# Degree count of a graph layer: three one-hots of nine on GpSimd

### What is the reference?

```python
loop = jnp.arange(N)
src, dst = jnp.concatenate([edge_index[0], loop]), jnp.concatenate([edge_index[1], loop])
deg = jax.ops.segment_sum(jnp.ones_like(src, dtype=x.dtype), dst, num_segments=N)
dinv = jax.lax.rsqrt(jnp.maximum(deg, 1e-12))
coef = (dinv[src] * dinv[dst])[:, None]
xw = x @ Wg
gcn = jax.ops.segment_sum(xw[src] * coef, dst, num_segments=N) + bg
Q = jax.nn.relu(x @ Wq + bq)
V = x @ Wv + bv
out = _former(Q, V) + gcn + V          # _former: attention by cos and sin moments
out = jax.nn.relu(_layer_norm(out, gamma, beta))
return _layernorm(x + out)
```

### Which lines change?

GpSimd makes three of the nine modulo one-hots of a bin, DVE three and ACT three staircases. TensorE waits for all three engines before it uses a bin, and GpSimd waits, as the others do, until the buffer is free.

```diff
-    GROUP, STAIRS = 9, 4
+    GROUP, STAIRS = 9, 3
     HOTS = GROUP - STAIRS
+    DVE_HOTS = 3
...
         @block.gpsimd
+            pool.sem_inc(s["hots_ready"], LEAD)
...
+            pool.wait_ge(s["columns_ready"], 1)
+            for b in range(3 * HIST_TILES):
+                pool.wait_ge(s["bins_used"], freed(b, 2))
+                for c in range(DVE_HOTS, HOTS):
+                    last = pool.tensor_scalar(mod_hot[b % 2][:, c, :], iota_bf[:, :], column(dst_mod, b * GROUP + c), None,
+                                              ALU.is_equal)
+                last.then_inc(s["hots_ready"], 1)
...
         (VectorE)
-                for c in range(HOTS):
+                for c in range(DVE_HOTS):
                     last = dve.tensor_scalar(mod_hot[half][:, c, :], iota_bf[:, :], column(dst_mod, c0 + c), None,
                                              ALU.is_equal)
...
         (TensorE)
                 pe.wait_ge(s["bins_ready"], done(b))
                 pe.wait_ge(s["stairs_ready"], done(b))
+                pe.wait_ge(s["hots_ready"], done(b))
```

More of the change, by code:

```diff
@@ L237, in build_layer @@
             "edges_turned", "edges_kept", "limits_ready", "limits_turned", "ranges_ready",
-            "ranges_turned", "schedule_ready", "dst_staged", "bins_used", "bins_ready", "g_x_split",
+            "ranges_turned", "schedule_ready", "dst_staged", "bins_used", "bins_ready", "hots_ready", "g_x_split",
             "degrees_summed", "dinv_ready", "chunk_hot",
```

### What does the profiler show before the change?

One profiled execution on the slowest core, in us unless ns is written; L12 is line 12 of the kernel. 1 busy time (PEld: TensorE's weight loads), 2 busy tenths in 40 slices (PEclk: granted clock), 3 DMA queues, 4 the chain that ended last, 5 costly groups with the idle time before them and its releaser, 6 DMA issues.

```text
span 1729.2 us, 24840 instructions
## 1 busy us (share of the span) xinstructions
PE 1544.8 (89%) x7715; PEld 1029.9 (60%) x7715; DVE 1113.1 (64%) x3259; ACT 624.3 (36%) x1419; POOL 916.0 (53%) x1019
## 2 busy tenths in 40 slices
PE   5788865799999999968999989999799999999995
PEld 4566643465565555535665655655577776777774
DVE  6999655355555555545555555555578887878886
ACT  5999775112121111112222222222233333333433
POOL 1000000666666666665766746766566666666661
PEclk8999987899999999988999989999899999999998
DMA  6444466788898898976888858888688988888893
GB/s 221 141 151 161 173 245 250 252 283 292 290 311 291 290 300 282 303 253 202 258 261 255 261 185 267 274 263 270 214 257 276 287 280 276 283 282 286 275 288 119
DMA packets 179573, 436.98 MB, mean 253 GB/s; under 512 B 24558, under 2 KB 26218, under 8 KB 179432
## 3 DMA queue, kind: packets, MB, share of 16 engines
q0 software_dynamic: 71120, 236.74, 44.4%
q1 hardware_dynamic: 87180, 160.05, 27.5%
q10 hardware_dynamic: 21132, 38.50, 5.8%
HBM read 357.97 MB, written 77.23 MB: 252 GB/s over the span
## 4 chain that ended last, share of the span: by engine, by line
PE 42%; DVE 8%; issue 6%; ACT 2%; another core or an unknown queue 1%; DMA 1%; DVEq 0%; ACTq 0%; POOL 0%
PE bank L1234 9%; PE bank L1236 9%; PE bank L1235 9%; PE bank L1333 7%; PE bank L1335 6%; DVE one_hot L958 2%; PE bank L1477 1%; PE bank L1275 1%; ACT operands L717 1%; DVE stage L1176 1%; DVE stage L1167 1%; DVE stage L1165 1%; DVE stage L1179 1%; PE bank L1416 1%
## 5 line engine op out<-in xcount | busy, mean ns | idle before, releaser
L522 POOL DMA_INDIRECT gathered<-scaled_g,index_slots x882 | 876.7, 994 | 465.7 <-PE bank L1335 227.0
L1234 PE MATMUL bank<-weights,operands 128*128 128x512 f32 x784 | 408.9, 522 | 14.0 <-issue 11.0
L1333 PE MATMUL bank<-gathered,one_hot 128*128 128x512 f16 x882 | 348.1, 395 | 55.0 <-issue 31.0
L958 DVE TENSOR_SCALAR one_hot<-tile_nodes,dst_slots,gathered 128x128 bf16<-128x128 f32 x882 | 277.6, 356 | 160.3 <-DMA gathered<-scaled_g,index_slots 93.3
L1335 PE MATMUL bank<-gathered,one_hot 128*128 128x512 f16 x882 | 339.2, 385 | 0.0
L1235 PE MATMUL bank<-weights,operands 128*128 128x512 f32 x784 | 312.8, 399 | 0.0
L1236 PE MATMUL bank<-weights,operands 128*128 128x512 f32 x784 | 311.2, 397 | 0.0
L1333 PEld LDWEIGHTS bank<-gathered,one_hot 128*128 128x128 bf16 x882 | 84.8, 96 | 272.8 <-issue 220.3
L1234 PE MATMUL bank<-operands 128*128 128x512 f32 x392 | 199.5, 509 | 0.0
L1234 PEld LDWEIGHTS bank<-weights,operands 128*128 128x128 f32 x784 | 150.1, 191 | 80.5 <-issue 12.2
L1088 DVE TENSOR_TENSOR operands<-nodes,operands 128x512 fp32r<-128x512 f32 x98 | 67.8, 692 | 167.8 <-issue 96.1
(11 more groups left out here) (217 smaller groups left out, 2248.3 us busy)
## 6 DMA issues: line engine op xcount, KB each, us to landing
turned_x<-operands SPq DMA_DIRECT2D x49, 512.0 KB, 3.5
operands<-turned_x SPq DMA_DIRECT2D x49, 512.0 KB
stage<-values SPq DMA_DIRECT2D x98, 256.0 KB
stage<-in_x SPq DMA_DIRECT2D x96, 256.0 KB, 2.9
gathered<-scaled_g,index_slots POOLq DMA_INDIRECT x882
scaled_g<-pairs SPq DMA_DIRECT2D x49, 260.0 KB, 2.1
pairs<-scaled_g SPq DMA_DIRECT2D x49, 260.0 KB
values<-stage ACTq DMA_DIRECT2D x49, 256.0 KB
```

Of the source, the lines that this page charges most:

```text
L522: pool.indirect_dma_start(out=plain(row_ring[k % RING]), out_offset=None, in_=table, in_offset=bass.IndirectOffsetOnAxis(ap=index_slots[:, ...
L958: dve.tensor_scalar(one_hot[:, k % HOT, :], tile_nodes[:, seq % 2, :], column(dst_slots, seq % 2 * PER_TILE + k), scale_of(row), ALU.is_eq ...
L1234: pe.matmul(out_ap, a_hi, b_hi, start=start and n == 0, stop=False, skip_group_check=True)
L1333: pe.matmul(gcn_banks[seq % 2][:, :], one_hot[:, k % HOT, :], hi, start=k == 0, stop=False, skip_group_check=True)
```

### How long did it take before?

| what | value |
|---|---|
| median of three runs | 1735.7 us (1735.36 to 1735.89) |
| profiled execution | 1731.41 us, span 1729.2 us |
| PE busy | 1544.8 us (89%) |
| DVE busy | 1113.1 us (64%) |
| ACT busy | 624.3 us (36%) |
| POOL busy | 916.0 us (53%) |
| mean granted TensorE clock | 0.961 of full speed |

### What did the forecast say?

ACT and DVE were taken to bound the degree count together; relieving both gains about 0.85 us a tile, 26 us over 31 tiles, half lost to GpSimd beside DVE: 13 us less than before, 1723 us, range 1703 to 1772.

### What happened to the run time?

New time over old: 1.0265, so slower.

The kernel takes 1781.7 us (median of 8 runs, 1775.9 to 1782.9) against 1735.5 us before: a ratio of 1.0265, 95% interval 1.0253 to 1.0277, or 46 us more. In the traces 41 of the 46 us are there when the count ends. The bin products run from 25.1 to 188.5 us before and from 25.6 to 230.1 us after, so 31 tiles take 163.4 us and then 204.5 us: 5.27 us a tile, and 6.60 us. The first gather starts 40.6 us later (306.7 and 347.3 us). The last 5 us come in the stages behind it, whose code is the same in both kernels. One line of products (L1413, now L1424) starts for the last time at 1007.8 us before and at 1050.3 after, 42.5 us later, and another (L1477, now L1488) for the first time at 1249.5 and 1295.3, 45.8 later. So some 3 of the 5 us arise between these two; why is open.

A forecast was written before the change was run, and what follows sets the result against it.

The forecast's parts named there:

- Its picture of the stage before: Degree count, first 31 tiles: ACT and DVE full together at about 5.1 us a tile, both falling near 4.1 us.
- Nine are 2.6 us, well inside a tile: Degree count: GpSimd's nine one-hots a tile, priced at an affine select's 292 ns each, take 2.6 us.
- half of the gain: Degree count: of 26 us gained over 31 tiles, half is lost to GpSimd and DVE using SBUF side by side.
- The rival: Degree count: GpSimd and DVE alternate whole instructions; tile 1.8 (division) + 1.6 (one-hots) + 2.6 (GpSimd) = 6.0 us; 1764 us; slower 0.41.

### Why was the prediction wrong?

It forecast 1723 us, faster, and the kernel takes 1781.7 us, slower, also outside its range of 1703 to 1772 us. Its picture of the stage before held: VectorE and ScalarE were full together, and both did fall. VectorE was busy 148 of 160 us in the count before and 132 of 200 us after, ScalarE 152 and 132. What failed was the new third engine.

**The main cause: three one-hots of nine, which is nine a tile, are more than GpSimd can make in a tile's time.** It was busy for 99.8 of 100 us in the middle of the count, with 756 ns an instruction. Nine a tile set a tile of 6.60 us, where it was 5.27 us; 31 tiles give 41 of the 46 us. (Neighbouring records overlap a little: 99.8 us for 135 instructions are 0.74 us each.) The first two points below are its parts, each with the size that the runs gave it.

- **The cost of the instruction was mis-sized.** The step was: "Nine are 2.6 us, well inside a tile", from an affine select of 128 elements that took 292 ns. With VectorE's one-hots left out, the one-hot with a per-partition scalar has a median of 601 ns; nine are 5.2 to 5.4 us, twice the term, and about the 5.27 us of a tile before. So there was nothing to gain at three of nine even with GpSimd undisturbed. An affine select of the same width was no price for it: each column beyond 64 costs the one-hot 2.5 ns (440 ns at 64 columns, 601 at 128).
- **The wait for VectorE was named but taken too small.** The prediction gave up half of the gain for GpSimd and VectorE side by side, 13 us. It is worth 43 us (1781.7 less 1739.1). VectorE makes two kinds: modulo one-hots, with one SBUF input, and the division one-hots of a bin in one instruction, with two. With everything kept and only one input of the division one-hots read from PSUM in place of SBUF, GpSimd's instruction fell to 620 ns and the kernel to 1739.1 us, a ratio to before of 1.0014 (1.0001 to 1.0026). With VectorE's division one-hots left out it was 631 ns and 1745.1 us; with its modulo one-hots left out, 729 ns and 1776.3 us. So the instruction with two SBUF inputs is what GpSimd mostly waits for; the other kind is worth 27 ns of the 756 there.
- **The rival had the direction, and only half of the mechanism.** It had the engines take turns by whole instructions and gave 1764 us, at a chance of 0.41, from the same 292 ns. With 5.4 us for GpSimd its own sum, 1.8 + 1.6 + 5.4, is 8.8 us a tile, where 6.60 was measured; that 1764 lies as near as it does is two errors that offset each other. GpSimd waits for VectorE, but VectorE's instructions grew only from 616 to 633 ns and from 252 to 296 ns beside a GpSimd that is hardly ever idle. The Trainium skill, SBUF — State Buffer, section "Who interferes with whom", says that a VectorE instruction with two SBUF inputs contends with a GpSimd instruction that reads SBUF. The run with the PSUM input bears this out. Of VectorE's two-port modes the same section of the Trainium skill says that whoever issues first gets the shared pair for the whole instruction and the other blocks fully. No run here shows which of VectorE's instructions ran in such a mode. None of its division one-hots waited out a GpSimd instruction of 590 ns: the longest took 777 ns, against 627 before.
- **The clock is not the cause.** The granted clock was 0.91 of full speed between 30 and 230 us after, against 1.00 in the count before, so part of it ran at the 1.2 GHz level. TensorE had waited more before that: it was busy 143 of 200 us, against 130 of 160. In the same stretch GpSimd is busy 197 of 200 us, so TensorE's speed doesn't set the pace; with the division one-hots reading from PSUM the clock is back at 1.00 between 40 and 180 us.

A smaller share alone doesn't repair it. With two one-hots on GpSimd and four on VectorE the kernel took 1.0022 times the time of before (1.0004 to 1.0039), since each GpSimd instruction rose to 877 ns. With two and the PSUM input it took 0.9943 times (0.9926 to 0.9959). So a gain, of 0.6%, came only with the smaller share and the PSUM input together. Open is why 5 us are added behind the count, in stages that are the same in both kernels: the traces have the kernel 40.6 us late at the first gather, 42.5 at 1050 us and 45.8 at 1295 us.

### What carries over to other kernels?

Before work moves to an idle engine, price the very instruction there: same operation, same kind of scalar, same width. Multiply by its count in one period, and compare with the period, not with the engine's idle share. If the target is GpSimd, look at which VectorE instructions run beside it: one with two SBUF inputs holds GpSimd up, and reading one of the inputs from PSUM took that away at no cost to VectorE. When three engines feed a fourth, the period is at least the longest of them, so the share has to follow the measured price of each.

### What was unexpected about the hardware?

GpSimd's `tensor_scalar` of 128 columns took 601 ns (median) with a per-partition scalar and 527 ns with a constant, against 292 ns for an affine select of the same width (f32); bf16 or f32 input made no difference. Its contention with VectorE is nearly one-sided here: a GpSimd instruction of 0.59 us took 1.06 us when started together with a VectorE instruction with two SBUF inputs, while that one took its usual 0.61 us. And fewer instructions on GpSimd did not mean less waiting: with six a tile in place of nine, the mean rose from 756 to 877 ns.
